# The last normalised input is turned in the full and in the rounded type, and their scaled difference is added to it

**Profile.** How to read it: one execution, slowest core, us unless ns; L and a number is a source line. 1 busy time by engine, 2 the same in 40 slices (tenths; PEclk the granted TensorE clock), 3 DMA queues, 4 the chain that set the end, 5 groups by cost and what they waited for, 6 DMA issues and landing times.

```text
span 711.2 us, 12231 instructions
## 1 busy us (share of the span) xinstructions
PE 697.0 (98%) x4085; PEld 592.6 (83%) x4085; DVE 549.5 (77%) x1175; ACT 395.2 (56%) x603; POOL 300.5 (42%) x151
## 2 busy tenths in 40 slices
PE   8999999999999999999999999999999999999986
PEld 7888888888888888888888888879989999999975
DVE  5988578658748857866865874767999999999994
ACT  4563454535546446345553654654867667676752
POOL 2353223404504503331340440200388887888780
DMA  8702022021001102202102100832887878788600
GB/s 310 271 30 75 1 74 74 0 74 59 15 22 59 66 0 74 74 0 74 64 9 74 59 0 0 348 157 79 338 292 285 339 301 340 298 336 301 282 7 16
DMA packets 20293, 93.77 MB, mean 132 GB/s; under 512 B 2608, under 2 KB 3760, under 8 KB 11440
## 3 DMA queue, kind: packets, MB, share of 16 engines
q1 hardware_dynamic: 20272, 93.50, 35.5%
HBM read 93.17 MB, written 0.33 MB: 131 GB/s over the span
## 4 chain that ended last, share of the span: by engine, by line
PE 91%; DVE 4%; DMA 3%; issue 1%; ACT 1%; SPq 0%; POOLq 0%; POOL 0%; DVEq 0%
PE bank L389 24%; PE bank L391 22%; PE bank L390 22%; PE bank L608 10%; PE bank L516 5%; PE bank L687 3%; DMA w_hs_sb<-in_w_hs 1%; DMA wqo_raw<-in_wq 1%; PE bank L487 1%; PE bank L396 1%; DVE decay L1291 1%; PE bank L443 1%; PE bank L696 1%; PE bank L659 1%; PE bank L736 1%
## 5 line engine op out<-in xcount | busy, mean ns | idle before, releaser
L1448 POOL TENSOR_TENSOR wqo_lo<-wqo_raw,wqo_hi 128x2048 fp32r<-128x2048 f32 x15 | 69.6, 4640 | 192.3 <-ACT wqo_hi L744 163.6
L1121 DVE TENSOR_TENSOR pt_lo<-bank,pt_hi 128x512 fp32r<-128x512 f32 x128 | 87.6, 689 | 51.6 <-ACT pt_hi L818 50.8
L818 ACT ACTIVATE pt_hi<-bank 128x512 fp32r<-128x512 f32 x128 | 75.6, 597 | 57.0 <-PE bank L516 57.0
L1435 POOL TENSOR_TENSOR k_lo<-rope_a,k_hi 128x512 fp32r<-128x512 f32 x32 | 42.8, 1338 | 104.2 <-ACT k_hi L762 104.2
L1082 DVE CUSTOM_DVE_ANT_0 probs<-bank,mask_sb 128x512 f32<-128x512 f32 x128 | 82.0, 686 | 0.1
L1481 POOL TENSOR_TENSOR w_out_lo<-w_out_sb,w_out_hi 128x2048 fp32r<-128x2048 f32 x16 | 73.5, 4591 | 16.2 <-ACT w_out_hi L931 16.2
L1486 POOL TENSOR_TENSOR w_gate_lo<-w_gate_sb,w_gate_hi 128x2048 fp32r<-128x2048 f32 x15 | 69.3, 4618 | 18.0 <-ACT w_gate_hi L923 18.0
L516 PEld LDWEIGHTS bank<-ident_r,probs_r 128*128 128x128 f32 x512 | 55.8, 140 | 19.2 <-DVE pt_lo L1121 5.1
L808 ACT ACTIVATE probs<-probs,neg_max 128x2048 f32<-128x2048 f32 x31 | 61.9, 2001 | 0.9 <-DVE neg_max L1072 0.8
L608 PE MATMUL bank<-xnT,w_hs_sb 128*128 128x128 f32 x512 | 60.6, 277 | 1.0 <-DMA w_hs_sb<-in_w_hs 1.0
L516 PE MATMUL bank<-ident_r,probs_r 128*128 128x128 f32 x512 | 57.8, 238 | 1.5 <-DVE pt_lo L1121 1.5
(11 more groups left out here) (193 smaller groups left out, 1728.2 us busy)
## 6 DMA issues: line engine op xcount, KB each, us to landing
w_hs_sb<-in_w_hs SPq DMA_DIRECT2D x16, 1024.0 KB, 4.8
w_gate_sb<-in_w_gate SPq DMA_DIRECT2D x16, 1024.0 KB, 4.8
w_out_sb<-in_w_out SPq DMA_DIRECT2D x16, 1024.0 KB, 6.3
wqo_raw<-in_wq SPq DMA_DIRECT2D x8, 1024.0 KB, 4.7
wqo_raw<-in_wo SPq DMA_DIRECT2D x8, 1024.0 KB, 4.8
decay<-decay_rows SPq DMA_DIRECT2D x16, 512.0 KB, 6.8
ctx_raw<-in_ctx_t SPq DMA_DIRECT2D x3, 1024.0 KB, 11.2
wk_raw<-in_wk SPq DMA_DIRECT2D x8, 256.0 KB, 2.7
```

Of the source, the lines that this page charges most:

```text
L818: act.activation(pt_hi[t % 3], ring_b[(t + 1) % 2][:, :], ACT.Copy).then_inc(s["pt_hi_ready"], 1)
L1121: dve.tensor_tensor(pt_lo[t % 3], ring_b[(t + 1) % 2][:, :], pt_hi[t % 3].bitcast(F32), ALU.subtract)\
L1448: pool.tensor_tensor(wqo_lo[:, :, :], wqo_raw[:, :, :], wqo_hi[:, :, :].bitcast(F32), ALU.subtract)\
```

**Timings so far.**

| | before |
|---|---|
| median of 3 runs | 716.35 us |
| the runs | 713.92 to 716.79 us |
| profiled execution, its own time | 712.92 us |
| its span | 711.2 us |
| TensorE (matmul) busy | 697.0 us (98%) |
| VectorE busy | 549.5 us (77%) |
| ScalarE busy | 395.2 us (56%) |
| GpSimd busy | 300.5 us (42%) |
| share of the chain that ended last: TensorE, VectorE, DMA | 91%, 4%, 3% |

**Reference program.**

```python
x = x + xattn(layernorm(x), ctx, ctx, mask, wq, wk, wv, wo)
x = x + mamba2(layernorm(x), in_proj_w, conv_w, conv_b, dt_bias, A_log, D, norm_weight, out_proj_w)

low, high = weight_quantized % 16, weight_quantized // 16
q = stack([low, high], axis=1).reshape(512, 32, 16)
w = (weight_scales[:, :, None] * (q - weight_zero_points[:, :, None])).reshape(512, 512)
x = x + einsum('bsi,oi->bso', layernorm(x), w) + bias
```

**Modification.** A second name, `xn_r` of type F32R (`float32r`, here called the rounded type), is laid over the memory of `xn`. Behind the four transposes of `xn` TensorE transposes `xn_r` as well, in four pieces with the identity of that type, into bank 6. VectorE waits for both, subtracts `xnT` from bank 6 into `squares`, and adds ten million times this difference to `xnT`. The matmuls of the last layer wait for this last operation in place of ScalarE's copy. Three semaphores are new.

```diff
--- before.py
+++ after.py
@@ -83,6 +83,9 @@
         qx_lo = sb("qx_lo", [P, KC, P], F32R, for_q)
         qx_hi = sb("qx_hi", [P, KC, P], F32R, for_q)
         for_q.close()
+        to_turn = ExitStack()
+        xn_r = sb("xn_r", [P, DM], F32R, to_turn)
+        to_turn.close()
         xn = sb("xn", [P, DM])
         bias_bc = sb("bias_bc", [P, DM])
         xnT = sb("xnT", [P, KC, P])
@@ -254,7 +257,7 @@
             attn_hi_ready attn_lo_ready ctx_hi_ready ctx_lo_ready wk_hi_ready wk_lo_ready wv_hi_ready wv_lo_ready
             kproj_ready krope_mul krope_add k_hi_ready k_lo_ready qproj_ready qrope_mul qrope_add qT_mm qT_hi_ready
             qT_lo_ready vproj_ready v_copied vT_mm v_hi_ready v_lo_ready scores_ready scores_masked neg_max_ready
-            probs_ready pT_mm pt_hi_ready pt_lo_ready pv_ready inv_sum_ready inv_hi_ready inv_lo_ready diag_ready
+            probs_ready xn_turned_r turns_differ xnT_checked pT_mm pt_hi_ready pt_lo_ready pv_ready inv_sum_ready inv_hi_ready inv_lo_ready diag_ready
             bcast_mm bcast_ready attn_out_ready oproj_ready res_added small_in dequant_in dt_in gate_in0 gate_in1
             hs_in0 hs_in1 wout_in0 wout_in1 dt_mm dt_step dt_act neg_a a_dt_ready bc_mm bc_tap bc_tap_added bc_conv
             bc_act_ready aT_mm step_decay_ready decay_rows_stored decay_in0 decay_in1 same_step_ready scan_ready g_mm gm_ready
@@ -729,7 +732,11 @@
             for c in range(KC):
                 transpose_weights(c)
             transpose_norm(3)
-            pe.wait_ge(s["xnT_ready"], 2)
+            for c in range(KC):
+                last = pe.transpose(bank[6][:, c * P:(c + 1) * P].bitcast(F32R), xn_r[:, c * P:(c + 1) * P],
+                                    ident_r[:, :])
+            last.then_inc(s["xn_turned_r"], 1)
+            pe.wait_ge(s["xnT_checked"], 1)
             for dst, cols in zip((bank[5], bank[0]), HALVES):
                 for c in range(KC):
                     pe.wait_ge(s["wT_ready"], c + 1)
@@ -1403,6 +1410,12 @@
             dve.wait_ge(s["xn_ready"], 3)
             dve.wait_ge(s["bias_in"], 16)
             dve.tensor_tensor(xres[:, :], xres[:, :], bias_bc[:, :], ALU.add).then_inc(s["ffn_bias"], 1)
+            dve.wait_ge(s["xnT_ready"], 2)
+            dve.wait_ge(s["xn_turned_r"], 1)
+            flat = xnT[:, :, :].rearrange("p c t -> p (c t)")
+            dve.tensor_tensor(squares[:, :], bank[6][:, :], flat, ALU.subtract).then_inc(s["turns_differ"], 1)
+            dve.wait_ge(s["turns_differ"], 1)
+            dve.scalar_tensor_tensor(flat, squares[:, :], 1e7, flat, ALU.mult, ALU.add).then_inc(s["xnT_checked"], 1)
             dve.wait_ge(s["ffn_bias"], 1)
             for half, src in enumerate((bank[5], bank[0])):
                 cols = HALVES[half]
```

**Forecast.** It saw no throughput limit, only a serial chain behind the last layer norm. Two VectorE operations and hand-overs add 0.68 + 0.74 + 0.08 = 1.50 us to 716.35 us, giving 717.85 us; predicted 717.8 us, between 715.4 and 719.4 us.

**Effect.** Change in run time: +0.62%.

| | before | changed |
|---|---|---|
| median of 17 runs each | 714.3 us | 719.37 us |
| the runs | 711.51 to 718.3 us | 715.81 to 722.33 us |
| ratio to before, 95% interval | | 1.0062 (1.0043 to 1.0081) |
| profiled execution, its own time | 712.92 us | 721.4 us |
| its span | 711.2 us | 719.7 us |

The kernel became slower by 0.62%, which is 0.0062 x 714.3 = 4.4 us, between 3.1 and 5.8 us; the two medians lie 5.1 us apart. The two profiled executions are 8.5 us apart, which is more than the ratio says, so the difference has to be located first.

A forecast was written before the change was run, and what follows sets the result against it.

The forecast's parts named there:

- The rounded turning is hidden behind ScalarE's copy: Behind the first turning: four rounded-type transposes, about 0.53 us, run during ScalarE's 0.61 us copy and add at most 0.1 us.
- The subtraction: Between copy and last matmuls: VectorE's first new operation, taken to cost 0.68 us like a 128x512 addition out of PSUM.
- the multiply-and-add: Between copy and last matmuls: VectorE's second new operation, 0.48 us on 256 columns plus 0.26 us, so 0.74 us on 512.
- the hand-overs: Between copy and last matmuls: two more at 0.04 us each, together 0.08 us.
- The clock stays: At the last matmuls: no fall from 2.4 to 1.2 GHz despite about 1.6 us idle; the fall got one chance in twelve.
- The two stretches that were named: Evidence for a kept clock: TensorE idle 0.69 us of one stretch and 1.62 us of another, clock 1.00 in both.
- The price of a lost clock: Last sixteen matmuls: their 3.73 us would double, 716.35 + 1.50 + 3.73 = 721.6 us; one chance in twelve.
- The base: Whole kernel before the change: 716.35 us, to which the sum of 1.50 us was added.

**Why the prediction's range held by luck, and its account of the clock was wrong.**

The prediction was 717.8 us, between 715.4 and 719.4 us, with 0.88 on a time within 0.5% of before. The median was 719.37 us, just inside the range, but the ratio of 1.0062 is slower by over 0.5%, to which it had given 0.10.

The cause, outright: the two VectorE operations lie in full between the copy of the turned input and the last matmuls, which is 1.45 us, and they leave TensorE idle for 1.8 us, whereupon the granted clock falls to 0.50 over most of the last sixteen matmuls and makes them take 5.42 us in place of 3.73 us, which is another 1.69 us. With twelve turns of the identity added, so that TensorE stood idle for 0.50 us only, and both operations still in place, the clock stayed at 1.00 and the matmuls took 3.72 us.

- **The rounded turning is hidden behind ScalarE's copy: right.** With the turning alone the end took 4.41 us, as in the kernel before, and the ratio was 0.999 (0.997 to 1.0011).
- **The subtraction takes 0.68 us, the multiply-and-add 0.74 us, the hand-overs 0.08 us, together 1.50 us: right.** They took 0.69, 0.69 and 0.07 us, together 1.45 us. The row behind the 0.68 us was called an addition, but is a multiplication of the same size out of PSUM; the subtraction took nearly as long. The multiply-and-add was carried over from a row on 256 columns that read PSUM; this one reads and writes SBUF only, and was 0.05 us cheaper.
- **The clock stays, eleven chances in twelve: wrong, and this is the step that failed.** The mechanism had been named, with idle time of "about 1.6 us in place of 0.7 us". It was set aside because the clock had stayed at 1.00 over two stretches with 0.69 and 1.62 us of idle time. But the 1.62 us were two pieces, 0.93 us and 0.69 us, with four transposes between them. The change stretched the second piece to 1.84 us, while the first, in full 1.08 us long, still lay ahead of the eight transposes: TensorE was then idle for 2.9 us out of the 3.9 us ahead of the last matmuls, where it had been 1.8 us out of 2.4 us. The two stretches that were named show nothing like that. And they were one execution: behind one and the same wait of 2.0 us near 690 us the clock stayed at 1.00 in the profile of the kernel before and fell to 0.50 in that of the changed kernel, so a clock kept once does not show that it is kept.
- **The price of a lost clock, 3.73 us: too high.** It was worked out as if all sixteen matmuls ran at half the clock. The clock came back before they ended, and the loss was 1.69 us with the changed kernel and 1.38 us (5.11 against 3.73 us) with the VectorE operations alone. At that price a lost clock gives 716.35 + 1.50 + 1.69 = 719.5 us, 0.45% more, and would have asked for a chance that counts, since it sits next to the 0.5% bound.
- **The base and the range: luck.** The 716.35 us were the median of three runs, 2.05 us above the 714.3 us of all 17. From 714.3 us the same sum gives 715.8 us and the same range 713.35 to 717.35 us, and 719.37 us lies 2.0 us above it. The base, too high, made up for part of the loss that had been left out.

Of the 8.5 us between the profiled executions, 3.14 us lie in the changed end, and the other 5.34 us were there when the copy started. A load of weights that took 11.67 and not 9.34 us, and 32 matmuls behind it that took 5.41 and not 3.84 us at a lost clock, account for 2.33 + 1.57 = 3.9 us of them, and a third slow stretch near 692 us for 1.27 us. The late load (11.46 us) and the slow stretch near 692 us both appeared in the kernel with the rounded turning alone, which was no slower than before, so nothing shows them to be a part of what the change costs.

The mean clock of the runs fits. A slow stretch of 3.40 us costs 0.5 x 3.40 / 719.7 = 0.0024 of the mean, so a mean of 0.997 or 0.998 is one such stretch, 0.995 two and 0.993 three. The six traces bear this out: none at 1.000 (the kernel before), three at 0.993 (the changed kernel), two at 0.995 (the VectorE operations alone, and the subtraction alone), one at 0.997 or 0.998 (the rounded turning alone, and TensorE kept busy). Counted so, each of the 17 runs of the changed kernel has at least one slow stretch, and each of the 9 with the VectorE operations alone; of 28 runs of the kernel before, 8 have none, and of 12 with TensorE kept busy, 5 have none. Per run they are 36/17 = 2.1 in the changed kernel, 19/9 = 2.1 with the VectorE operations alone, 24/28 = 0.9 in the kernel before, 7/12 = 0.6 with TensorE kept busy and 13/12 = 1.1 with the subtraction alone (19/17 = 1.1 in the kernel before, measured beside it). The changed kernel has about one more than the kernel before, as it must if the clock is lost at its end in every run.

What stays open: the end explains 3.14 us, and the ratio says 4.4 us (3.1 to 5.8). The end alone lies at the lower edge of the interval. By the mean clocks the changed kernel has 36/17 - 24/28 = 1.26 slow stretches more; at 1.69 us each, with the 1.45 us of VectorE, that is an estimate of 3.6 us. Whether the rest is chance between runs that spread over 6.5 and 6.8 us, or a little more of the change, these runs don't tell.

**What to carry to other kernels.**

A wait that is put between two bursts of TensorE in a serial tail costs its own length and, if the clock falls, part of the next burst again: here 1.45 us of VectorE cost 3.14 us. Look at the idle time on both sides of a short burst, as it will be after the change, and compare it with a stretch of the trace just as idle. Even such a stretch at 1.00 is one draw: where only one execution was profiled, give the lost clock a chance that counts, and price it by a stretch of slow matmuls, not by the whole burst. If the wait can't be avoided, transposes of an identity into a free bank held the clock here, and they cost nothing as they ended before the wait did. Take the base, too, from more than three runs where the runs spread over more than the change.

**What the hardware showed that was not expected.**

- The clock fell after less idle time than expected, and not at once: 0.9 us into the matmuls behind 1.81 us of idle time, and within the idle time where that was 2.12 us long. With 1.1 us of idle time it fell in the profiled execution, and was kept in at least 2 of 12 runs. So it depends on the execution too, not on the length of the gap alone.
- The same holds at two places that the change does not touch. Behind the wait of 2.0 us for GpSimd near 690 us the clock fell in two of the six profiled executions (6.15 us for matmuls that took 4.55 us) and stayed in four. Behind about 3 us of idle time near 515 us it fell in four executions and stayed in one, where the 32 matmuls took 3.84 us in place of 5.4 to 5.5 us.
- At the same granted clock the same matmuls took the same time to a hundredth: the last sixteen matmuls took 3.73 us in all three traces with the clock at 1.00, and 5.42 us in both traces in which the clock fell behind or at their start.
